# Choosing two experts of eight: 15 VectorE operations in place of 19, and the softmax quotient formed later

### Which function is being tuned?

```python
def _L0_attn_ref(x, Wq, bq, Wk, bk, Wv, bv, Wo, bo):   # 16 heads of 32
    # qp, kp = elu(projection) + 1; v = projection
    kv = kv + jnp.einsum('bhd,bhe->bhde', kt, vt)
    ksum = ksum + kt
    num = jnp.einsum('bhd,bhde->bhe', qt, kv)
    den = jnp.einsum('bhd,bhd->bh', qt, ksum)[..., None] + EPS
    # out = num / den, then the output projection
...
    cap = int(CAPACITY_FACTOR * N / E)          # 1.25 * 16384 / 8
    probs = jax.nn.softmax(x @ gate_w.T, axis=-1)
    top2_w, top2_idx = jax.lax.top_k(probs, 2)
    a_e = top2_idx.reshape(-1)
    counts = jnp.bincount(a_e, length=E)
    keep = counts <= cap
    valid = keep[a_e]
    # two matmuls of an expert with silu between, on the tokens that chose it
    contrib = y[a_e, p] * (a_w * valid.astype(x.dtype))[:, None]
...
    x = x + _L0_attn_ref(_layernorm(x, axis=-1), ...)
    x = x + _L0_ffn_ref(_layernorm(x, axis=-1), ...)
```

### What was edited?

The greatest logit is found once: after the shift by it, the greatest entry is the one that is exactly zero, so the first choice is taken from the shifted logits (now in a scratch buffer) without the exponential, which is written to `z_all` from that buffer. The second choice is made from the exponentials and not from the quotients. The sum of the exponentials goes to a new tile `z_sum`, and its reciprocal and the quotient are formed in the experts' phase. The count is step 12 and TensorE waits for it alone; the sum and the product with the choice are steps 13 and 14. The steps are laid out anew: 2 to 5, then 6 to 10 in the first tile, 11 to 14 in the second, none in the third; in the last block 0 and 1, 2 to 4, 5 to 7, 8 to 10, and 11 to 14 within the last logits.

```diff
--- before.py
+++ after.py
@@ -171,13 +171,13 @@
         return n
 
 
-CHOOSE_STEPS, SHIFTED, Z_LINKS = 19, 2, 6
+CHOOSE_STEPS, SHIFTED, COUNTED, Z_LINKS = 15, 2, 13, 6
 
 
 def attention(nc, ctx, io, n_blocks, keepers, capacity):
 
 
-    z_all, ident, ones, keep, any_kept = (keepers[n] for n in ("z_all", "ident", "ones", "keep", "any_kept"))
+    z_all, z_sum, ident, ones, keep, any_kept = (keepers[n] for n in ("z_all", "z_sum", "ident", "ones", "keep", "any_kept"))
     x_t = io["x"].rearrange("(n p) d -> n p d", p=P)
     x_feat = io["x_t"].rearrange("(k p) t -> p k t", p=P)
     moments_dram = nc.dram_tensor("moments_rows", (2, P, TPB, 2), F32, kind="Internal").ap()
@@ -505,10 +505,14 @@
 
         return [m for m, (a, b) in enumerate(PARTS[:4]) if b == t]
 
+    def by_expert(w, blocks):
+
+        return w[:, 0:blocks * TPB * E].rearrange("p (t e) -> p t e", e=E)
+
     def exponential(act, m):
         a, b = PARTS[m]
         act.wait_ge(chosen.handle, m * CHOOSE_STEPS + SHIFTED)
-        act.activation(z_all[:, a * TPB:b * TPB], z_all[:, a * TPB:b * TPB], ACT.Exp).then_inc(exp_done.handle, 1)
+        act.activation(z_all[:, a * TPB:b * TPB], by_expert(scratch[1], b - a), ACT.Exp).then_inc(exp_done.handle, 1)
 
     block = ctx.enter_context(nc.Block())
 
@@ -827,7 +831,7 @@
         run(pe, body)
 
         for m in range(len(PARTS)):
-            pe.wait_ge(chosen.handle, chosen.at((m + 1) * CHOOSE_STEPS - 1))
+            pe.wait_ge(chosen.handle, chosen.at(m * CHOOSE_STEPS + COUNTED))
             mm = pe.matmul(ring[:, 0, 0:E], ones, count[:, m], start=m == 0, stop=m == len(PARTS) - 1)
         mm.then_inc(counted.handle, 1)
 
@@ -1057,8 +1061,8 @@
 
             a, b = PARTS[m][0] * TPB, PARTS[m][1] * TPB
             shape, n = [P, b - a, E], m * CHOOSE_STEPS
-            z, top = z_all[:, a:b], top_prob[:, 0:b - a]
-            key, picked = (w[:, 0:(b - a) * E].rearrange("p (t e) -> p t e", e=E) for w in scratch)
+            z, top, summed_z = z_all[:, a:b], top_prob[:, 0:b - a], z_sum[:, a:b]
+            key, other = (by_expert(w, PARTS[m][1] - PARTS[m][0]) for w in scratch)
             top_wide = top.unsqueeze(2).to_broadcast(shape)
             order_wide = order.unsqueeze(1).to_broadcast(shape)
             if 0 in steps:
@@ -1069,59 +1073,46 @@
                 dve.tensor_reduce(top, z, AXX, ALU.max).then_inc(chosen.handle, 1)
                 dve.wait_ge(chosen.handle, n + 1)
             if 1 in steps:
-                dve.tensor_tensor(z, z, top_wide, ALU.subtract).then_inc(chosen.handle, 1)
+                dve.tensor_tensor(other, z, top_wide, ALU.subtract).then_inc(chosen.handle, 1)
                 dve.wait_ge(chosen.handle, n + 2)
             if 2 in steps:
-                dve.wait_ge(exp_done.handle, m + 1)
-                dve.tensor_reduce(top, z, AXX, ALU.add).then_inc(chosen.handle, 1)
+                dve.scalar_tensor_tensor(key, other, 0.0, order_wide, ALU.is_equal, ALU.mult).then_inc(chosen.handle, 1)
                 dve.wait_ge(chosen.handle, n + 3)
             if 3 in steps:
-                dve.reciprocal(top, top).then_inc(chosen.handle, 1)
+                dve.tensor_reduce(top, key, AXX, ALU.max).then_inc(chosen.handle, 1)
                 dve.wait_ge(chosen.handle, n + 4)
             if 4 in steps:
-                dve.tensor_tensor(z, z, top_wide, ALU.mult).then_inc(chosen.handle, 1)
+                dve.tensor_tensor(key, key, top_wide, ALU.is_equal).then_inc(chosen.handle, 1)
                 dve.wait_ge(chosen.handle, n + 5)
             if 5 in steps:
-                dve.tensor_reduce(top, z, AXX, ALU.max).then_inc(chosen.handle, 1)
+                dve.wait_ge(exp_done.handle, m + 1)
+                dve.scalar_tensor_tensor(other, key, -2.0, z, ALU.mult, ALU.add).then_inc(chosen.handle, 1)
                 dve.wait_ge(chosen.handle, n + 6)
             if 6 in steps:
-                dve.tensor_tensor(key, z, top_wide, ALU.is_equal).then_inc(chosen.handle, 1)
+                dve.tensor_reduce(top, other, AXX, ALU.max).then_inc(chosen.handle, 1)
                 dve.wait_ge(chosen.handle, n + 7)
             if 7 in steps:
-                dve.tensor_tensor(key, key, order_wide, ALU.mult).then_inc(chosen.handle, 1)
+                dve.tensor_tensor(other, other, top_wide, ALU.is_equal).then_inc(chosen.handle, 1)
                 dve.wait_ge(chosen.handle, n + 8)
             if 8 in steps:
-                dve.tensor_reduce(top, key, AXX, ALU.max).then_inc(chosen.handle, 1)
+                dve.tensor_tensor(other, other, order_wide, ALU.mult).then_inc(chosen.handle, 1)
                 dve.wait_ge(chosen.handle, n + 9)
             if 9 in steps:
-                dve.tensor_tensor(picked, key, top_wide, ALU.is_equal).then_inc(chosen.handle, 1)
+                dve.tensor_reduce(top, other, AXX, ALU.max).then_inc(chosen.handle, 1)
                 dve.wait_ge(chosen.handle, n + 10)
             if 10 in steps:
-                dve.scalar_tensor_tensor(key, picked, -2.0, z, ALU.mult, ALU.add).then_inc(chosen.handle, 1)
+                dve.tensor_tensor(other, other, top_wide, ALU.is_equal).then_inc(chosen.handle, 1)
                 dve.wait_ge(chosen.handle, n + 11)
             if 11 in steps:
-                dve.tensor_reduce(top, key, AXX, ALU.max).then_inc(chosen.handle, 1)
+                dve.tensor_tensor(key, key, other, ALU.add).then_inc(chosen.handle, 1)
                 dve.wait_ge(chosen.handle, n + 12)
             if 12 in steps:
-                dve.tensor_tensor(key, key, top_wide, ALU.is_equal).then_inc(chosen.handle, 1)
-                dve.wait_ge(chosen.handle, n + 13)
+                dve.tensor_reduce(count[:, m], key.rearrange("p t e -> p e t"), AXX, ALU.add).then_inc(chosen.handle, 1)
             if 13 in steps:
-                dve.tensor_tensor(key, key, order_wide, ALU.mult).then_inc(chosen.handle, 1)
+                dve.tensor_reduce(summed_z, z, AXX, ALU.add).then_inc(chosen.handle, 1)
                 dve.wait_ge(chosen.handle, n + 14)
             if 14 in steps:
-                dve.tensor_reduce(top, key, AXX, ALU.max).then_inc(chosen.handle, 1)
-                dve.wait_ge(chosen.handle, n + 15)
-            if 15 in steps:
-                dve.tensor_tensor(key, key, top_wide, ALU.is_equal).then_inc(chosen.handle, 1)
-                dve.wait_ge(chosen.handle, n + 16)
-            if 16 in steps:
-                dve.tensor_tensor(picked, picked, key, ALU.add).then_inc(chosen.handle, 1)
-                dve.wait_ge(chosen.handle, n + 17)
-            if 17 in steps:
-                dve.tensor_reduce(count[:, m], picked.rearrange("p t e -> p e t"), AXX, ALU.add).then_inc(chosen.handle, 1)
-                dve.wait_ge(chosen.handle, n + 18)
-            if 18 in steps:
-                dve.tensor_tensor(z, z, picked, ALU.mult).then_inc(chosen.handle, 1)
+                dve.tensor_tensor(z, z, key, ALU.mult).then_inc(chosen.handle, 1)
 
         def last_logits(st):
 
@@ -1136,7 +1127,7 @@
             dve.wait_ge(z_link.handle, z_link.at(st.lin(Z_LINKS, st.off, 3)))
             dve.tensor_tensor(z_b, z_b, gate_o, ALU.add).then_inc(z_link.handle, 1)
             dve.wait_ge(z_link.handle, z_link.at(st.lin(Z_LINKS, st.off, 4)))
-            choose(4, range(17, CHOOSE_STEPS))
+            choose(4, range(11, CHOOSE_STEPS))
             dve.wait_ge(z_rstd.handle, 1)
             dve.tensor_tensor(z_all[:, bass.ds(tiles, TPB), :], z_b, over(rstd1, E), ALU.mult).then_inc(z_last.handle, 1)
 
@@ -1177,9 +1168,6 @@
                     turn_keys(st.off, 3)
                 if last and proj and attn:
                     turn_keys(st.off + 1, 0)
-                if c == 2 and proj:
-                    for m in part_begun(st.off - 1):
-                        choose(m, range(17, CHOOSE_STEPS))
                 if attn:
                     dve.wait_ge(o_hi.handle, o_hi.at(st.lin(TPB, st.off, c + 1)))
                     dve.tensor_tensor(o_wide[1], num, o_wide[0].bitcast(F32), ALU.subtract).then_inc(o_lo.handle, 1)
@@ -1205,7 +1193,7 @@
                     moments(st, (2 * c, 2 * c + 1))
                 if c < 2 and proj:
                     for m in part_begun(st.off - 1):
-                        choose(m, range(2, 6) if c == 0 else range(13, 17))
+                        choose(m, range(2, 6) if c == 0 else range(11, CHOOSE_STEPS))
                 if last and turns:
                     split_x_low(st, 2)
                 if last and not attn:
@@ -1219,19 +1207,19 @@
                     split_low(dve, "wo_t")
                     set_gates(dve)
                 if st.alone() and last:
-                    choose(4, range(13, 17))
+                    choose(4, range(8, 11))
                 if attn:
                     residual(st, c)
                     if c != 2 or not proj:
                         residual_moments(st, c)
                 if c == 0 and proj:
                     for m in part_begun(st.off - 1):
```

(13 more changed lines are left out.)

### What does the profiler show before the change?

One profiled execution on the slowest core, in us unless ns is written; L12 is line 12 of the kernel. 1 busy time (PEld: TensorE's weight loads), 2 busy tenths in 40 slices (PEclk: granted clock), 3 DMA queues, 4 the chain that ended last, 5 costly groups with the idle time before them and its releaser, 6 DMA issues. The chain is left out here.

```text
span 1927.3 us, 60211 instructions
## 1 busy us (share of the span) xinstructions
PE 1894.4 (98%) x25412; PEld 1662.2 (86%) x25412; DVE 1580.7 (82%) x3379; ACT 663.7 (34%) x1297; POOL 890.8 (46%) x981
## 2 busy tenths in 40 slices
PE   7999999999999999999999999999999999999996
PEld 6888888888888888888888888888888888888885
DVE  6878777888879887878878987878788897878787
ACT  4333333333333333333333333333333333333331
POOL 3345553455453555534554444555445544355522
PEclk9999999999999999999999999999999999999998
DMA  6343234333233332333433344323433324343222
GB/s 208 100 133 111 87 108 132 117 119 111 91 123 120 124 122 76 123 123 111 128 101 103 112 124 131 111 90 108 130 116 122 106 89 127 120 124 122 73 72 79
DMA packets 171199, 218.00 MB, mean 113 GB/s; under 512 B 24368, under 2 KB 85808, under 8 KB 170928
## 3 DMA queue, kind: packets, MB, share of 16 engines
q1 hardware_dynamic: 170928, 214.13, 35.3%
HBM read 151.02 MB, written 63.04 MB: 111 GB/s over the span
## 5 line engine op out<-in xcount | busy, mean ns | idle before, releaser
L1286 POOL TENSOR_TENSOR k_sum<-k_sum,q_raw 128x512 f32<-128x512 f32 x128 | 165.3, 1291 | 553.0 <-DVE q_raw L944 553.0
L848 ACT ACTIVATE e_tmp<-ring,bias_n 128x512 f32<-128x512 f32 x256 | 176.2, 688 | 508.9 <-PE ring L660 506.5
L933 DVE TENSOR_TENSOR s_mask<-ring,causal 128x512 f32<-128x512 f32 x512 | 314.6, 675 | 0.0
L678 PE MATMUL ring<-wv_hi,xt_hi 128*128 128x260 f32 x1024 | 298.9, 292 | 0.0
L678 PE MATMUL ring<-wv_hi,xt_lo 128*128 128x260 f32 x1024 | 289.2, 282 | 0.0
L678 PE MATMUL ring<-wv_lo,xt_hi 128*128 128x260 f32 x1024 | 289.2, 282 | 0.0
L678 PE MATMUL ring<-wo_hi,o_hi 128*128 128x260 f32 x1024 | 287.0, 281 | 2.0 <-ACT o_hi L898 1.9
L678 PE MATMUL ring<-wo_hi,o_lo 128*128 128x260 f32 x1024 | 286.7, 284 | 1.1 <-DVE o_lo L1185 1.1
L678 PE MATMUL ring<-wo_lo,o_hi 128*128 128x260 f32 x1024 | 287.7, 282 | 0.0
L898 ACT ACTIVATE o_hi<-num_ps 128x512 fp32r<-128x512 f32 x128 | 76.4, 597 | 467.9 <-PE num_ps L758 467.9
L660 PE MATMUL ring<-xt_hi,wk_hi 128*128 128x512 f32 x512 | 208.6, 407 | 3.3 <-DVE xt_lo L1002 1.7
(11 more groups left out here) (142 smaller groups left out, 4055.2 us busy)
## 6 DMA issues: line engine op xcount, KB each, us to landing
x_tok<-in_x SPq DMA_DIRECT2D x128, 256.0 KB, 3.9
res<-in_x SPq DMA_DIRECT2D x128, 256.0 KB, 2.7
out<-res SPq DMA_DIRECT2D x128, 256.0 KB, 2.1
x_in<-in_x_t SPq DMA_DIRECT2D x124, 256.0 KB, 4.6
keys_turned<-k_turned SPq DMA_DIRECT2D x112, 256.0 KB, 2.0
k_tok<-keys_turned SPq DMA_DIRECT2D x448, 64.0 KB, 2.0
x_rows<-moments_rows SPq DMA_DIRECT2D x31, 512.0 KB, 3.6
k_t<-in_wk_t SPq DMA_DIRECT2D x4, 256.0 KB, 4.5
```

The lines of the kernel that those rows point to most:

```text
L678: mm = pe.matmul(bank[:, 0:HW], rows[a](k), w[b][:, k, h, :], start=n == 0, stop=n == 3 * KD - 1)
L848: act.activation(e_tmp[:, m], bank, ACT.Relu, bias=bias_n[:, m, g:g + 1], scale=-1.0).then_inc(phi_relu.handle, 1)
L933: dve.tensor_tensor(s_mask[:, j], ring[:, st.bank(u)].rearrange("p (g t) -> p g t", g=KD), repeat(causal, KD), ALU.mult).then_inc(free[st. ...
L1286: pool.tensor_tensor(k_sum[:, g], k_sum[:, g], q_raw[:, g], ALU.mult).then_inc(prod.handle, 1)
```

### What were the times without the change?

| what | value |
|---|---|
| median of 3 runs | 1926.53 us (1926.5 to 1927.26) |
| the profiled execution | 1929.05 us, its span 1927.3 us |
| TensorE matmul (PE) | 1894.4 us busy, 98% |
| TensorE weight load (PEld) | 1662.2 us, 86% |
| VectorE (DVE) | 1580.7 us, 82% |
| GpSimd (POOL) | 890.8 us, 46% |
| ScalarE (ACT) | 663.7 us, 34% |
| DMA, hardware queue | 35.3% of 16 engines |
| granted TensorE clock, mean | 0.996 |

### Did it help?

The edit hardly moved the run time (-0.33%).

The changed kernel took 1920.62 us (median of 8 runs, 1919.13 to 1924.97), the kernel before 1926.72 us on the same chip (median of 8): a ratio of 0.9967 with a 95% interval of 0.9958 to 0.9977, or 6.1 us between the medians. The profiled execution's span fell from 1927.3 to 1920.0 us.

The account below looks back on a forecast made before the run. TensorE was taken to bound the long middle and a VectorE chain the tail; 3.1 us from the middle plus 1.7 us from the tail made 4.8 us, so 1921.7 us, range 1920.0 to 1925.0 us.

Parts of the forecast that it names:

- 1.7 us from the end: VectorE chain after the last tile's shift 1.47 us shorter; last block 0.25 and 0.5 us off, 0.47 us given back.
- the three waits: TensorE's waits at L716, after each of the first three parts begins, 3.6 us together; 2 to 3.6 us expected to go.
- The size of that term: Middle, 590 to 1680 us: 3.1 us likeliest off TensorE's waits, with the reciprocal starting about 0.9 us earlier, not more.
- taking the count and the product out of the third tile: Block after a part begins: removes 0.62 and 1.24 us (1.86 us) of VectorE work ahead of the denominators' reciprocal.
- The choice of the last part: VectorE tail, last shift to end of count: 3.92 us becomes eleven steps of 0.22 us, 2.45 us; 1.47 us less.
- The last block: Lone last block: 0.25 us and 0.5 us come off ahead of two splits, 0.47 us returns behind the last logits.
- the 0.47 us to give back behind the last logits: Last block: two more steps there cost 0.47 us, as VectorE ends its pair just as GpSimd's power ends.
- The feared collision in the second tile: Moved count and product collide with GpSimd, delay bank releases, cost TensorE about 2 us per part: 1931 us; slower had 0.04.

### Why was the prediction right, and where its terms were off?

The prediction gave 1921.7 us, 4.8 us less, as 3.1 us from the middle and 1.7 us from the end. Measured were 1920.62 us and 6.1 us less (ratio 0.9967, 0.9958 to 0.9977).

**The main cause.** The gain is made of 4.16 us in the middle and 1.91 us in the last block and behind it (from the traces, block by block). In the middle, VectorE is no longer late in the block after each of three large parts. TensorE's spreading matmuls there need the reciprocal of the denominators and a PSUM bank that a VectorE copy frees 0.80 us behind the reciprocal's last operation. That operation ended at 636.79 us where 635.55 us would have been in time, and it now ends at 635.28 us (all times put on the clock of the kernel before). Of these 1.51 us, 0.76 us come from a reciprocal that starts earlier, and 0.75 us from its last operation, which took 1.94 us beside a GpSimd operation and now takes 1.19 us.

**How much the four steps did by their number.** The run that put 18 operations ahead of the reciprocal (the kernel before has 17, the changed one 13), the added ones as repeated reductions that GpSimd did not draw out, lost 1.43 of the 4.16 us again. It lost 0.69 us more at a fourth part, where the change had gained nothing. Its reciprocal started only 0.06 us later than the changed kernel's. So the number of operations alone, without the collisions of the old steps, brings back a third of the loss. A comparison in the first tile of the kernel before took 1.19 us beside GpSimd, and the reduction at its place in that run took 0.39 us; this difference is about as large as the 0.70 us by which that run's reciprocal started ahead of the kernel before. It is not a split of the gain into two shares, since either alone may be enough to bring the start forward.

**That the three waits would go: right.** They vanished from the trace. The prediction put them down to the parts of the reciprocal; the last thing waited for was the bank that the copy behind them frees:

```profile
PE ring L716 <- DVE gate_x L965: 3.6, 3, 1.3
```

**The size of that term: too small, 3.1 us for 4.16.** The prediction said that the reciprocal can start about 0.9 us earlier, and not more, since the denominators' matmul ends near 629.5 us. It did start 0.76 us earlier, right behind the split of the numerators, for which VectorE had stood idle 2.04 us. The step that was off comes after it: the prediction left the 1.94 us of the operation at its end as they were, and 1.46 us of those (1.94 less the 0.48 of the shortest) were a collision with GpSimd, which the new timing shortened by 0.75 us. It also took the waits from the row of TensorE's matmuls, 3.6 us; the row of its weight loads had them at 4.1 us, and the blocks' dates give 4.16.

```profile
PEld ring L716 <- DVE rden L1202: 4.1, 3, 1.5
```

**That taking the count and the product out of the third tile does it: wrong as a reason.** With the last three steps back in the third tile the changed kernel kept its time (ratio 0.9965, 0.9953 to 0.9977). With the two operations moved one tile earlier and all 19 steps kept, the kernel before became slower (1.0013, 1.0004 to 1.0022): TensorE's waits went from one place to two others. VectorE had no gap from 600 to 638 us, and in such a stretch a move within the queue takes nothing out of it and changes what collides with what. What counted was how late VectorE came to the bank's release, by its number of steps and by its collisions.

**The choice of the last part: right.** 1.47 us were expected between shift and count, 1.43 us measured; with the exponential waited for early and five reductions repeated, 4.12 us came back where 2.69 us had been.

**The last block: right in sum, by luck.** 0.75 us were expected and 0.76 us measured, and of the 0.47 us to give back behind the last logits only 0.28 us were. The steps of the sum were others. The first split came 0.81 us earlier on account of a collision that was no longer met (the shift took 1.04 us before and 0.23 us after, with GpSimd's bias addition beside it in the kernel before). With all 19 steps kept and less work on GpSimd it came 0.81 us earlier too, so this is timing and not the shorter chain. Then 0.57 us of it were lost, as TensorE waited 1.3 us and not 0.5 us for keys that come back from DRAM. Only then came the 0.53 us of the shorter chain ahead of the third split. From run to run this block is worth between -1.45 and +1.11 us against the kernel before, more than the steps in it.

The forecast was too small by 1.06 us in the middle and 0.2 us in the last block and the end together, and the measured time lies only 0.62 us inside the lower end of its range.

**The feared collision in the second tile: did not come.** Count, sum and product took 0.63, 0.41 and 0.43 us there.

**What stays open.** How the 4.16 us divide between fewer steps and fewer collisions is open: no run takes out the four steps and keeps every collision. How they would divide if no operation of VectorE ever met GpSimd was not settled either: the run that halved GpSimd's work on x left the product at 1.25 us and the reciprocal's end at 1.50 us.

### What carries over to other kernels?

Where an engine has no gap, its lateness at a deadline is what matters and not the place of one operation in the queue; first date the deadline (here 635.55 us, from three traces that miss it by different amounts), then see whether the change makes it. Taking out four steps of 0.4 us was worth 1.4 us of TensorE's time per part, since the lateness fell below zero; a third of it was lost again when operations that do not collide were put in their stead. Placing the steps otherwise was worth nothing, and with all 19 kept it cost 0.13%. Before adding up a gain, take the longest operation of a group against its shortest: 1.94 against 0.48 us on one line says that a share of the wait is a neighbour's.

### What did the runs show of the hardware?

VectorE operations with both tensor inputs in SBUF could be drawn out until a GpSimd operation had ended. The same operation at the reciprocal's end took 0.47 us at its shortest and 1.94 us at its longest, and in the kernel before GpSimd's operation of 1.65 us began with it. The timeline of VectorE:

```profile
634.85 1.94 DVE L1202 SCALAR_TENSOR_TENSOR rden<-rden_high,lo_rows,den 128x256 fp32r<-128x256 f32 x1
```

and of GpSimd:

```profile
634.85 1.65 POOL L1279 TENSOR_TENSOR x_in<-x_in,x_rows 128x512 f32<-128x512 f32 x1
```

VectorE's ended at 636.79 us, 0.29 us after GpSimd's. The masks of the scores, with one input in PSUM, took 2.41 us for four in the same tile, beside GpSimd too, and were not drawn out. The Trainium skill, page "SBUF — State Buffer", section "Who interferes with whom", says that a VectorE instruction with two SBUF inputs contends with a GpSimd instruction that reads SBUF, over a port pair that is an exclusive lock, and that the order of issue decides which of the two is blocked. These rows agree, and one turned the other way does too: with the changed kernel's steps in its third tile VectorE's operation began first, at 631.09 us, and took 0.47 us, and the GpSimd operation from 631.18 us took 1.87 us where its neighbours took 1.60 to 1.64 us. Not expected was that the loss repeats: in the kernel before with its steps moved, two splits in a row lay under two GpSimd operations in a row and took 3.64 us, where they took 1.28 us in the changed kernel with its steps in the third tile.

The start of the kernel is worth up to 3.5 us by itself. In the eight traces the lead before any step of the choice was -0.17, -0.12, 0, 1.10, 1.20, 1.96, 3.27 and 3.38 us, in no relation to the kernel. It went with when TensorE came to full pace under the first projections. The matmuls of 128x512 began 0.43 us apart until about 17.8 us in the changed kernel, 18.7 us in the kernel before and 19.1 us in the latest one. In the three kernels that led by 1.10, 3.27 and 3.38 us they began 0.23 us apart already at 15.4 us. The ratio is about that of the clock's two levels, 1.2 and 2.4 GHz, though the column of the granted clock shows 1.00 there. And it went with whether the clock was granted at 0.83 on average or at 1.00 between 30 and 40 us. From 36 to 38 us it was 0.50 in the kernel before, the lower level, and 1.00 in the changed one, though TensorE had been busy for 1.71 and 1.72 us of the 2 us before. A difference of two spans should be cleared of that stretch before it is explained.
